# Linear attention with fp32 scores on 32-row TensorE tiles in four PSUM banks, masks ahead of the masked products, normalisations on ScalarE

**Profiler page.** How to read it: one execution, slowest core, us unless ns; L and a number is a source line. 1 busy time by engine, 2 the same in 40 slices (tenths; PEclk the granted TensorE clock), 3 DMA queues, 4 the chain that set the end, 5 groups by cost and what they waited for, 6 DMA issues and landing times. The chain is left out here.

```text
span 1104.0 us, 23270 instructions
## 1 busy us (share of the span) xinstructions
PE 791.3 (72%) x7494; PEld 540.3 (49%) x7494; DVE 681.0 (62%) x2570; ACT 440.7 (40%) x1071; POOL 440.8 (40%) x638
## 2 busy tenths in 40 slices
PE   3899999889999700299704899999999981029970
PEld 2565656556565500277502555555555550027750
DVE  3778787777878677721103777777777756772110
ACT  3454545545454410022103566666666651002210
POOL 1231112222111120277843555556555542026884
PEclk9999999989999955589865999999999995558986
DMA  8300000000000000045545121222222210003554
GB/s 284 113 31 20 29 19 30 21 21 30 21 29 20 30 15 0 16 88 81 80 47 183 60 75 59 73 72 75 75 71 73 70 53 15 1 25 76 81 81 47
DMA packets 63471, 63.17 MB, mean 57 GB/s; under 512 B 14483, under 2 KB 56854, under 8 KB 63382
## 3 DMA queue, kind: packets, MB, share of 16 engines
q1 hardware_dynamic: 51094, 45.01, 12.7%
q0 software_dynamic: 12288, 17.05, 9.5%
HBM read 33.98 MB, written 28.05 MB: 56 GB/s over the span
## 5 line engine op out<-in xcount | busy, mean ns | idle before, releaser
L465 POOL TENSOR_TENSOR la_veps<-la_mv,eps 128x1 f32<-128x1 f32 x32 | 8.1, 254 | 254.3 <-DVE la_mv L596 254.3
L610 DVE TENSOR_TENSOR la_sc<-bank,la_causal 128x512 f32<-128x512 f32 x128 | 84.8, 683 | 6.4 <-PE bank L715 6.2
L206 PE MATMUL bank<-la_w,la_xT 128*128 128x256 f16 (+1 forms) x384 | 69.9, 333 | 7.8 <-DVE la_xT L530 7.8
L1357 POOL TENSOR_TENSOR wa_vw<-wa_kw,wa_nw 128x640 f32<-128x640 f32 x32 | 40.8, 1276 | 64.8 <-DVE wa_nw L1470 64.8
L723 PE MATMUL bank<-la_sc,la_v 128*32 128x128 f32 x1024 | 55.2, 288 | 14.7 <-DVE la_sc L610 11.8
L1687 PE MATMUL bank<-ident,wa_xn 128*128 128x128 f32 x128 | 27.3, 296 | 51.0 <-ACT wa_xn L1604 31.3
L952 POOL DMA_INDIRECT ma_rows<-rows_a,index x32 | 34.7, 1085 | 65.8 <-DVE index L1185 56.6
L965 POOL DMA_INDIRECT out_dram<-mb_y,index x32 | 50.8, 1586 | 20.1 <-issue 9.0
L1350 POOL TENSOR_TENSOR wa_qkw<-wa_kw,wa_qk 128x640 f32<-128x640 f32 x32 | 49.3, 1540 | 21.7 <-DMA wa_kw<-knear 21.5
L965 POOL DMA_INDIRECT middle<-ma_y,index x32 | 50.8, 1587 | 17.3 <-issue 8.7
L952 POOL DMA_INDIRECT mb_rows<-rows_b,index x32 | 31.6, 987 | 65.2 <-DVE index L1185 55.7
(11 more groups left out here) (365 smaller groups left out, 2506.2 us busy)
## 6 DMA issues: line engine op xcount, KB each, us to landing
wa_kw<-knear SPq DMA_DIRECT2D x32, 320.0 KB, 2.8
middle<-la_x SPq DMA_DIRECT2D x32, 128.0 KB, 1.7
rows_a<-la_xn SPq DMA_DIRECT2D x32, 128.0 KB, 1.7
out_dram<-wa_x SPq DMA_DIRECT2D x32, 128.0 KB, 2.2
rows_b<-wa_xn SPq DMA_DIRECT2D x32, 128.0 KB, 1.7
x_sb<-in_x_dram SPq DMA_DIRECT2D x7, 512.0 KB, 8.3
x_sb<-middle SPq DMA_DIRECT2D x7, 512.0 KB, 7.8
knear<-wa_qk SPq DMA_DIRECT2D x32, 80.0 KB, 1.6
```

The source lines that it names most:

```text
L206: last = pe.matmul(out, x[:, n, c, :], w[:, m, c, :], start=((n, m, c) == terms[0]), stop=((n, m, c) == terms[-1] and not after))
L610: dve.tensor_tensor(sc[:, g, :, :], SC[g % 2][:, :].rearrange("p (h t) -> p h t", t=P), causal[:, :].unsqueeze(1).broadcast_to([P, 4, P]), ...
L1357: pool.tensor_tensor(vw[:, :, :].rearrange("p w (h d) -> p (w h) d", d=HD), kw[:, r, :, :].rearrange("p w (h d) -> p (w h) d", d=HD), nw[: ...
```

**Starting point.**

| | before |
|---|---|
| median of 3 runs | 1104.36 us (1103.48 to 1106.71) |
| the profiled execution | 1105.89 us, its span 1104.0 us |
| TensorE matmul busy | 791.3 us (72%) |
| VectorE busy | 681.0 us (62%) |
| ScalarE busy | 440.7 us (40%) |
| GpSimd busy | 440.8 us (40%) |
| matmuls | 7494 |

**Computes.**

```
x = x + attn_a(layernorm(x))      # first attention: linear, causal   <- the change
x = x + ffn(layernorm(x))         # mixture of 8 experts
x = x + attn_b(layernorm(x))      # windowed softmax attention
x = x + ffn(layernorm(x))

# attn_a: x is (2, 2048, 256), 16 heads of 16
q = elu(x @ wq) + 1;  k = elu(x @ wk) + 1;  v = x @ wv
for each position t, for each head:
    S += k_t outer v_t;  z += k_t
    out_t = (q_t @ S) / (q_t . z + 1e-6)
out = out @ wo
```

**Patch.** The fp16 stacks go. q and k are transposed in fp32, four 128 x 128 transposes into the QK bank. ScalarE copies k out as it is and q twice, each time scaled by a 0/1 column (`parity`) that keeps the even or the odd heads' rows. A score product then has 32 rows (two heads' rows of k) and 256 columns (q for the even head, q for the odd head), in fp32; eight products a tile, each four on four different 32-row groups and into four banks. All four masks stand ahead of all masked products on both engines. Banks V, TQ and TK become one, T; v goes into bank X. The application of both layer norms goes from VectorE to ScalarE, as scale and bias, with a small VectorE instruction for the bias. The order of the work in each engine's slot changes with it. GpSimd gets waits that keep buffers apart, and the store of the normalised rows is issued one slot later.

```diff
-        sc = sb("sc", [P, 4, 4, P])
+        kT = sb("kT", [P, 2, C, P])
+        qP = sb("qP", [P, 2, C, 2, P])
+        sc = sb("sc", [P, ROWS, 4, P])
...
-        X, QK, V, TQ, TK, S0, S1, O = k.bank
-        SC = [S0, S1]
+        X, QK, T, O = k.bank[0:4]
+        SC = k.bank[4:8]
...
+                dve.reduce_sum(parity[:, :], diag[:, 0, :, 0].rearrange("p (b j) -> p b j", b=2), AX.X).then_inc(consts, 1)
...
+                def masked_scores(t, r):
+                    dve.wait_ge(sc_p, t * ROWS + (r + 1))
+                    if later(t, 1):
+                        dve.wait_ge(out_p, t)
+                    dve.tensor_tensor(sc[:, r, :, :], SC[r][:, :].rearrange("p (h t) -> p h t", t=P),
+                                      causal[:, :].unsqueeze(1).broadcast_to([P, 4, P]), ALU.mult).then_inc(sc_d, 1)
...
                 def slot(i, p):
...
+                    t, q = i + 2, p
+                    if active(t):
...
+                        dve.tensor_scalar(drop[:, q, 0:1], mv[:, q, 0:1], rstd[:, q, 0:1], -1.0, ALU.mult, ALU.mult).then_inc(drop_d, 1)
+                    if active(i):
+                        masked_scores(i, 0)
+                    t = i
+                    if active(t):
+                        dve.wait_ge(kv_p, t + 1)
+                        if later(t, 1):
...
+                        dve.scalar_tensor_tensor(kv[:, :, :, :].rearrange("p c h n -> p (c h) n"), kvp,
+                                                 keep[:, bass.ds(t, 1)],
+                                                 diag[:, :, :, :].rearrange("p c h n -> p (c h) n"),
+                                                 ALU.mult, ALU.mult).then_inc(kvm_d, 1)
+                    if active(i):
+                        masked_scores(i, 1)
                     t, q = i - 2, p
                     if active(t):
...
-                        dve.tensor_scalar(xn2[:, q, :], x1[:, q, :], mv2[:, q, 0:1],
-                                          rstd2[:, q, 0:1], ALU.subtract, ALU.mult).then_inc(xn2_d, 1)
...
+                        dve.tensor_scalar(drop2[:, q, 0:1], mv2[:, q, 0:1], rstd2[:, q, 0:1], -1.0, ALU.mult, ALU.mult).then_inc(drop2_d, 1)
+                    if active(i):
+                        masked_scores(i, 2)
+                        masked_scores(i, 3)
                     t, q = i + 1, (p + 1) % 2
                     if active(t):
                         dve.wait_ge(relu_d, t + 1)
...
                         dve.scalar_tensor_tensor(qk[:, q, :], ex[:, q, :], 1.0, relu[:, q, :], ALU.min,
                                                  ALU.add).then_inc(feat_d, 1)
-                    t, q = i, p
-                    if active(t):
-                        masked_scores(t, 0)
-                    t, q = i, p
-                    if active(t):
-                        masked_scores(t, 1)
...
+                    t, q = i + 3, (p + 1) % 2
+                    if active(t):
...
+                        dve.bn_stats(stats[:, q, 0:6], k.x[:, bass.ds(t, 1), :].squeeze(1)).then_inc(stats_d, 1)
...
                     t, q = i + 2, p
                     if active(t):
                         dve.wait_ge(xT_d, t + 1)
...
-                    t, q = i, p
-                    if active(t):
-                        masked_scores(t, 2)
...
-                    t, q = i + 1, (p + 1) % 2
-                    if active(t):
...
-                        dve.tensor_copy(stack[:, q, 0, :, 0:2, :],
-                                        qv[:, 0, :, :].unsqueeze(2).broadcast_to([P, H, 2, HD])).then_inc(hi_d, 1)
-                    t, q = i, p
-                    if active(t):
...
-                    t, q = i, p
-                    if active(t):
-                        masked_scores(t, 3)
-                    t, q = i + 1, (p + 1) % 2
-                    if active(t):
-                        qv = qk[:, q, :].rearrange("p (n h d) -> p n h d", n=2, h=H)
-                        dve.wait_ge(hi_d, (t + 1) * 2)
-                        dve.tensor_tensor(stack[:, q, 0, :, 2, :], qv[:, 0, :, :], stack[:, q, 0, :, 0, :],
-                                          ALU.subtract).then_inc(lo_d, 1)
-                        dve.tensor_tensor(stack[:, q, 1, :, 1, :], qv[:, 1, :, :], stack[:, q, 1, :, 0, :],
-                                          ALU.subtract).then_inc(lo_d, 1)
+                        if later(t, 2):
+                            dve.wait_ge(y_p, t - 1)
+                        dve.tensor_tensor(oT[:, q, 1, :, :], halves(T), oT[:, q, 0, :, :], ALU.subtract).then_inc(olo_d, 1)
...
-                        dve.tensor_scalar(xn[:, q, :], k.x[:, bass.ds(t, 1), :].squeeze(1), mv[:, q, 0:1],
-                                          rstd[:, q, 0:1], ALU.subtract, ALU.mult).then_inc(xn_d, 1)
...
                 def slot(i, p):
+                    t, q = i - 1, (p + 1) % 2
+                    if active(t):
+                        act.wait_ge(out_p, t + 1)
...
+                        act.activation(outT[:, q, :, :], O[:, :].rearrange("p (g t) -> p g t", g=4), ACT.Copy).then_inc(outT_d, 1)
...
+                    t, q = i + 2, p
+                    if active(t):
...
+                        act.activation(xn[:, q, :], k.x[:, bass.ds(t, 1), :].squeeze(1), ACT.Identity, bias=drop[:, q, 0:1],
+                                       scale=rstd[:, q, 0:1]).then_inc(xn_d, 1)
...
+                        act.activation(xn2[:, q, :], x1[:, q, :], ACT.Identity, bias=drop2[:, q, 0:1],
+                                       scale=rstd2[:, q, 0:1]).then_inc(xn2_d, 1)
...
-                        act.activation(stack[:, q, 1, :, 0:3:2, :],
-                                       qk[:, q, D:2 * D].rearrange("p (h d) -> p h d", h=H).unsqueeze(2).broadcast_to([P, H, 2, HD]),
-                                       ACT.Copy).then_inc(hi_d, 1)
+                        act.wait_ge(qkT_p, t + 1)
...
+                        queries = QK[:, 0:D].rearrange("p (c t) -> p c t", c=C)
+                        for b in range(2):
+                            act.activation(qP[:, q, :, b, :], queries, ACT.Identity, bias=none[:, :], scale=parity[:, b:b + 1])
+                        act.activation(kT[:, q, :, :], QK[:, D:2 * D].rearrange("p (c t) -> p c t", c=C), ACT.Copy).then_inc(pair_d, 1)
...
+                    if active(t):
+                        queries = QK[:, 0:D].rearrange("p (c t) -> p c t", c=C)
+                        act.activation(qT[:, q, :, :], queries, ACT.Copy).then_inc(qT_d, 1)
...
-                    t, q = i, p
-                    if active(t):
...
-                        act.activation(kS[:, q, :, :], TK[:, :].bitcast(fp16).rearrange("p (h t) -> p h t", t=P), ACT.Copy).then_inc(kS_d, 1)
...
-                        act.activation(qS[:, q, :, :], TQ[:, :].bitcast(fp16).rearrange("p (h t) -> p h t", t=P), ACT.Copy).then_inc(qS_d, 1)
...
-                def scores(t, q, g):
-                    if g < 2:
-                        if later(t, 1):
-                            pe.wait_ge(sc_d, t * 4 + (g - 1))
-                    else:
-                        pe.wait_ge(sc_d, t * 4 + (g - 1))
-                    r = 64 * (g % 2)
-                    for j in range(4):
-                        h = head(g, j)
-                        last = pe.matmul(SC[g % 2][:, j * P:(j + 1) * P], kS[r:r + 64, q, h // 2, :],
-                                         qS[r:r + 64, q, h // 2, :], start=True, stop=True)
-                    last.then_inc(sc_p, 1)
-
-                def attend(t, q, g):
-
-                    pe.wait_ge(sc_d, t * 4 + (g + 1))
-                    for j in range(4):
-                        last = pe.matmul(O[32 * j:32 * j + 32, g * P:(g + 1) * P], v1[:, q, 4 * g + j, :],
-                                         sc[:, g, j, :], start=False, stop=True, skip_group_check=True)
+                def attend(t, q, rows_of):
+                    pe.wait_ge(sc_d, t * ROWS + (max(rows_of) + 1))
+                    for g in range(4):
+                        for r in rows_of:
+                            last = pe.matmul(O[32 * r:32 * r + 32, g * P:(g + 1) * P], v1[:, q, 4 * g + r, :],
+                                             sc[:, r, g, :], start=False, stop=True, skip_group_check=True)
                     return last
 
                 def slot(i, p):
+                    t, q = i, p
+                    if active(t):
+                        pe.wait_ge(pair_d, t + 1)
+                        if later(t, 1):
+                            pe.wait_ge(sc_d, t * ROWS)
+                        for c in range(C):
+                            for r in range(ROWS):
+                                last = pe.matmul(SC[r][:, c * 2 * P:(c + 1) * 2 * P], kT[32 * r:32 * r + 32, q, c, :],
+                                                 qP[32 * r:32 * r + 32, q, c, :, :].rearrange("p b t -> p (b t)"), start=True, stop=True)
+                                if c == C - 1:
```

(177 more changed lines are left out.)

180 lines of the change are left out of this document (45 added, 135 removed).

**Forecast.** TensorE with its short waits was taken to set the pace. About 1.7 us a slot saved, less 0.4 given back, left 1.3 us, times 32 slots about 42 us: 1062 us, between 1040 and 1088.

**Effect.** New time over old: 0.946, so faster.

| | before | after |
|---|---|---|
| median | 1105.53 us (4 runs) | 1045.88 us (1042.30 to 1048.79, 4 runs) |
| ratio | | 0.946, 95% interval 0.9424 to 0.9495 |
| span of the profiled execution | 1104.0 us | 1047.0 us |
| matmuls | 7494 | 7046 |

The kernel is 59.7 us faster. The forecast was 1062 us, with 1040 to 1088 as its range.

What follows compares the result with a forecast made beforehand.

Steps and rivals of the forecast that it cites:

- TensorE sets the pace, VectorE is no limit: First attention's slots: TensorE, busy 10.3 us a tile, with its short waits bounds the time; VectorE, at 9.1, does not.
- 1.1 us a slot of TensorE work goes: First attention: stack transposes going saves about 1.0 us net; eight fp32 scores cost about 1.05 against 1.19.
- 0.6 us of waits goes: First attention: masked products' waits for masks (7.6 us) and transposes' for the stack (4.9 us), 0.6 a tile, mostly vanish.
- VectorE goes to 7.2 us: First attention, per slot: VectorE loses five passes of about 0.42 us for two tiny ones, reaching 7.2 us.
- ScalarE stays even: First attention: ScalarE loses two 1.02 us copies and a smaller one, gains five 256-column passes, about even.
- 0.4 us a slot is given back by the single bank T: State update, output transposes and projection in series through T, plus ScalarE's longer queue before the projection, cost 0.4 us.
- It ends slower if four row groups do not overlap in fp32: Scores: eight products would take 3.4 us, not 1.05; 2.4 us more a slot, about 1137 us; slower given 0.09.

**Why the prediction came out right, and which steps of it missed.**

The prediction was that the first attention gets about 1.3 us shorter in each of 32 slots, 42 us in all, 1062 us. It measured 1045.9 us, 59.7 us less than before: within the range, and 16 us beyond the likeliest case.

**The main cause.** A slot of the first attention fell from 11.22 to 9.27 us. In the changed kernel it is a loop in which TensorE (logits, scores, k-v product, q/k/v product, state product, output transposes) and VectorE (residual, statistics, state, four masks, feature map) work side by side. The stretch begins at the lo part of x2T (the second fp16 half of the second norm's transposed output) and ends at the denominator of the attention. In it the two engines' arms differ by 0.18 us in the slot read and by 0.09 us in the mean of 26; for the rest of the slot the engines take turns. The change shortened both engines' work, TensorE's by 1.40 us and VectorE's by 1.27 us a slot, and put the masks where VectorE otherwise waits for TensorE's long products, so that TensorE's idle time fell too, from 1.06 to 0.51 us. Each engine's work counts by itself in the changed kernel. With 0.8 us of VectorE work (two unused passes) put into each slot it took 1063.9 us, with 0.64 us of TensorE work (the product for v twice) 1064.5 us, with both 1066.7 us: either addition costs 18 us or more, and the two do not add. With masks and masked products late, and all the work still removed, it took 1110.5 us, and nothing of the gain was left. So less work pays only in an order that does not keep the engines waiting for each other.

One slot of the profiled execution of the kernel before took 14.65 us, where its neighbours took 11.16. In it a feature map took 2.48 us in place of 0.69 while GpSimd worked on a weight beside it, TensorE waited 2.10 us, and its granted clock was 0.54 from 240 to 245 us (timeline of the kernel before):

```profile
237.35 2.13 POOL L294 TENSOR_TENSOR w<-w 128x1024 f16<-128x1024 f32 x1
...
237.55 2.48 DVE L509 SCALAR_TENSOR_TENSOR la_qk<-la_ex,la_relu 128x512 f32<-128x512 f32 x1 [1.06 <-ACT la_relu L636]
...
240.78 0.65 PE L723 MATMUL bank<-la_sc,la_v 128*32 128x128 f32 x8 [2.10 <-DVE la_sc L610]
```

That is 3.5 of the 60.3 us between the two profiled executions. In the profiled execution after, the like happened to one state update, 1.29 us in place of 0.50, and its slot took 9.71 us. Whether every execution before had the long slot is not shown.

**What late masks cost, in the trace.** Groups from 60 to 300 us of the run in which masks and masked products stood late:

```profile
L526 DVE SCALAR_TENSOR_TENSOR la_qk<-la_ex,la_relu 128x512 f32<-128x512 f32 x21 | 14.5, 692 | 35.2 <-ACT la_relu L645 35.2
...
L509 DVE SCALAR_TENSOR_TENSOR la_kv<-bank,la_keep,la_diag 128x272 f32<-128x272 f32 x21 | 10.5, 501 | 37.6 <-PE bank L733 37.6
...
L704 PE MATMUL bank<-ident,la_o 128*128 128x128 f32 x42 | 9.2, 300 | 27.3 <-DVE la_o L541 27.3
...
L206 PE MATMUL bank<-la_wo,la_oT 128*128 128x256 f16 x126 | 17.4, 274 | 11.3 <-DVE la_oT L571 11.3
```

VectorE stood still for 1.8 us a slot ahead of the k-v mask and 1.7 us ahead of the feature map. The first two masks then stood in front of the division, for which TensorE waited 1.30 us a slot (0.32 in the changed kernel), and the third in front of the lo part of the output, for which it waited 0.54 (0.05 in the changed kernel). One slot's wait in the timeline of the same run:

```profile
227.03 0.44 PE L704 MATMUL bank<-ident,la_o 128*128 128x128 f32 x2 [1.29 <-DVE la_o L541]
```

A slot at full clock took 10.88 us there (223.59 to 234.47 us, from one state product to the next), 1.61 more than 9.27; the mean slot was 11.32 (351.0 us over 31), another 0.44 us, most of it from the clock, which the last section shows. The products' place moved with the masks', and the order was not that of the kernel before, in which four steps of masks and masked products stood interleaved. So the run does not divide the 65 us between the two, and the 65 us are no share of the 59.7: how long the changed kernel takes with exactly the former order is not shown.

**Step by step.**

- *TensorE sets the pace, VectorE is no limit.* The second half is wrong. VectorE's arm had 0.09 us to spare in the mean and 0.18 at most, and 0.8 us more on it cost 18.0 us. The busy shares of the changed kernel, 94% against 83%, hide it: VectorE idles mainly where the engines take turns, not where they run side by side. Of its 1.60 us of idle time a slot, 1.03 us lie ahead of the lo parts of the output and of x2T, which wait for ScalarE's copies (15.4 and 11.5 us over 26 tiles). That this step did not spoil the time was luck: the two arms came out equally long, and nothing in the forecast saw to it.
- *1.1 us a slot of TensorE work goes.* The direction was right, the term too small: busy time fell by 1.40 us a slot. The scores came out nearly as forecast, 1.15 us for eight products of 32 rows where 1.05 was computed. What the sum put at nothing is the masked products: the same 32 a tile took 1.73 us in four bursts before (37.3 us, 688 products) and 1.08 us in one burst after (28.1 us, 832 products). Each burst's record holds the drain behind it, and there are fewer bursts now. This is read from the traces and was not run by itself; groups overlap at their ends, so their differences do not add up to 1.40.
- *0.6 us of waits goes.* Right: the waits named, for masks and for the stack, are gone, and TensorE's idle time fell by 0.55 us a slot in all, the 0.6 less the 0.05 told below.
- *VectorE goes to 7.2 us.* It went to 7.68: it fell by 1.27 us, where 1.9 were forecast. The two small instructions for the biases take 0.18 and 0.20 us.
- *ScalarE stays even.* Right: 5.79 and 5.85 us. The norms cost it 0.6 us each, the two scaled copies of q 0.56 each.
- *0.4 us a slot is given back by the single bank T.* This step failed: 0.05 us was given back. That is 0.35 of the 0.65 us a slot by which the forecast gain of 1.3 fell short of the 1.95 measured; the term for TensorE's work makes up the other 0.3. The output transposes, which need the k-v mask first, wait 0.0 us: VectorE does that mask between the first two score masks (209.63 to 210.13 us in one slot), and TensorE gets to them at 212.27 us. The series of engine changes does cost TensorE a new wait, 0.32 us a slot for the division, but the wait ahead of the projection fell from 0.35 to 0.08 us. The rows, the first from the kernel before, the others from the changed one (60 to 300 us):

```profile
L206 PE MATMUL bank<-la_wo,la_oT 128*128 128x256 f16 x126 | 18.0, 281 | 7.4 <-DVE la_oT L538 7.4
```

```profile
L206 PE MATMUL bank<-la_wo,la_oT 128*128 128x256 f16 x157 | 21.8, 274 | 2.2 <-DVE la_oT L573 1.4
...
L704 PE MATMUL bank<-ident,la_o 128*128 128x128 f32 x52 | 11.4, 301 | 8.3 <-DVE la_o L545 8.3
```

- *It ends slower if four row groups do not overlap in fp32.* They do. The Trainium skill, "TensorE: Matmul & The Clock Gate", Part 3, says that small products on different row groups run concurrently and gives 3.07 times for four row tiles of 32 rows (with 512 columns); the trace agrees, with 1.15 us for eight products of 256 columns that would take about 3.4 us one by one (an estimate, 8 times 0.43, from 1.06 us for eight fp32 products of 128 columns).

**How the parts share the gain.** Norms on ScalarE: 8 us, with the masks early; nothing with the masks late (1110.7 us with the norms back on VectorE against 1110.5 without). So the parts do not add up, and no split of the 59.7 us into three terms is right. What stays open is what the stacks' removal is worth alone. The two additions stand for 0.8 of the 1.25 us that VectorE spent on stacks and for 0.64 us of TensorE work, and cost 20.8 us together; that suggests more than 20.8 us in the new order, but the stacks themselves were not put back.

**What to carry to other kernels.**

Before an engine is called no limit, find the two points where it meets the busiest engine, and compare what both do between them: here an engine busy for 83% of the time was as critical as one at 94%. To tell whether both limit, add work to each alone and then to both: alone 18.0 and 18.6 us, together 20.8. Put long independent work of the second engine (here the masks) where it would wait for the first one's longest product. It follows from the picture of two arms, though no run removed work from one alone, that less work on one engine brings at most the difference of the two arms. When a change merges buffers, look where the merged buffer is next needed before a price is put on it: here the earlier user was done 2.1 us ahead. And when a change gathers short bursts of one product into a long one, price that too: here it took 0.65 us a tile off the masked products.

**What the runs showed of the hardware.**

Products on four 32-row groups did not need to be interleaved in the program. With both products of a group one behind the other, the burst of eight took 1.17 us, against 1.15 us with the groups in turn. The records of its 16 instructions start like this, in ns from the first; the first line is the changed kernel (burst at 207.78 us), the second the one with the loops exchanged (burst at 206.71 us):

```
0 6 13 20 | 320 326 333 340 | 536 542 549 556 | 751 758 765 771
0 13 26 40 | 320 333 346 360 | 535 549 562 575 | 751 765 778 791
```

In both, four start together and later fours follow 216 ns apart. The spacing within a four doubles from 7 to 13 ns; why is not shown. The Trainium skill, "TensorE: Matmul & The Clock Gate", Part 3, says that products start and end strictly in program order. The exchanged run does not agree with that: in its program the first group's last product comes ahead of all products of the other groups, yet the semaphore increment behind that product comes 1.14 us after the start of the burst, with those of the other groups right behind it (1.20, 1.26 and 1.32 us). So each row group worked through its own products, side by side with the others. The four banks are the ones that "TensorEngine Tiling (Array Packing)" of the Trainium skill asks for in Gotcha 1, since different row tiles may not access one bank at a time; no run here tried less.

TensorE's granted clock fell inside slots of the run with masks and masked products late. Windows of 1 us of it (length, then busy time of TensorE, weight loads, VectorE, ScalarE and GpSimd, then clock):

```profile
203.00:204.00 1.00, 0.20 (x2) 0.20 (x2) 0.94 (x3) 0.84 (x3) 0.00 (x0) 1.00 0.03 8
204.00:205.00 1.00, 0.60 (x4) 0.20 (x2) 0.97 (x3) 0.66 (x2) 0.00 (x0) 1.00 0.00 0
205.00:206.00 1.00, 0.46 (x5) 0.39 (x5) 1.00 (x4) 0.92 (x2) 0.62 (x2) 1.00 0.00 0
206.00:207.00 1.00, 1.00 (x19) 0.78 (x21) 0.88 (x3) 0.53 (x2) 1.00 (x3) 0.70 0.00 0
207.00:208.00 1.00, 1.00 (x24) 0.82 (x16) 0.96 (x4) 0.00 (x0) 0.45 (x3) 0.50 0.14 49
```

TensorE had been busy for 0.20, 0.60 and 0.46 of three microseconds shortly before its clock fell to 0.50, the 1.2 GHz level, and it was back at 1.00, the 2.4 GHz level, from 210 us on. Its masked products took 1.94 us in that slot and 1.08 in the changed kernel. From 60 to 300 us this happened in one slot of three: those took 12.2 to 12.7 us, the others 10.5 to 11.1. The same waits of 1.29, 0.40 and 0.54 us stood in a slot (223.59 to 234.47 us) whose clock stayed at 1.00, so the waits alone do not decide which slot is hit. Over that stretch the mean clock was 0.95, with TensorE idle for 2.2 us a slot, against 1.00 in the changed kernel, with 0.51: here idle time that waits put into TensorE went along with a second cost.
